# A state-space scan kernel: GpSimd's and ScalarE's side work in another order, and the residual added by an identity product of TensorE

### What does this kernel compute?

```python
def mamba_block(x, ip_w, cw, cb, xp_w, dtp_w, dtp_b, A_log, Dp, op_w):
    xz = jnp.einsum('bsd,ed->bse', x, ip_w)
    xi, z = jnp.split(xz, 2, axis=-1)
    conv = causal_depthwise_conv(xi, cw) + cb       # 4 taps
    xi = jax.nn.silu(conv)
    dt, Bm, Cm = jnp.split(jnp.einsum('bse,fe->bsf', xi, xp_w), [DR_, DR_ + DS_], axis=-1)
    dt = jax.nn.softplus(jnp.einsum('bsr,er->bse', dt, dtp_w) + dtp_b)
    dA = jnp.exp(dt[..., None] * -jnp.exp(A_log))   # 16 states
    dBu = dt[..., None] * Bm[:, :, None, :] * xi[..., None]
    # per token: h = dA * h + dBu ; y = sum over states of h * C
    y = scan(dA, dBu, Cm) + xi * Dp
    y = y * jax.nn.silu(z)
    return jnp.einsum('bse,de->bsd', y, op_w)
for l in range(4):
    h = h + mamba_block(rmsnorm(h, norm_w[l]), ...)
```

### Which lines change?

On GpSimd the three softplus products move from slots 11, 12 and 13 to 13, 13 and 14, and the product for state 10 from slot 12 to 13. On ScalarE the norm moves from slot 3 to 4 behind a square, `bc_ev`, `spread`, `decay_of_dt` and the first square come one slot earlier, the lead waits for the first square alone, and a layer's new vectors are made ahead of slot 9's side work. On TensorE the second dt product follows the first in slot 9. The residual is no longer added by VectorE: TensorE adds hT through an identity product into the bank of the out projection, and ScalarE copies the bank to hT in slot 5. The softplus functions, the scans, their products and the buffers stay.

```diff
--- before.py
+++ after.py
@@ -250,9 +250,10 @@
                 else:
                     pe.wait_ge(s["res"], n)
                 for i in range(HALF):
-                    mm = pe.matmul(F[1][:, used(n):TOK], wo[layer(n) % 2][:, i, :], yz[:, i, used(n):],
-                                   start=(i == 0), stop=(i == HALF - 1))
-                mm.then_inc(s["out_mm"], 1)
+                    pe.matmul(F[1][:, used(n):TOK], wo[layer(n) % 2][:, i, :], yz[:, i, used(n):],
+                              start=(i == 0), stop=False)
+                pe.matmul(F[1][:, used(n):TOK], ident[:], hT[:, n % NB, used(n):],
+                          start=False, stop=True).then_inc(s["out_mm"], 1)
 
             def before(n):
 
@@ -263,8 +264,7 @@
                     4: lambda: out_mm(n - 1) if n else None,
                     6: lambda: xi_mm(n + 2, 0) if far else None,
                     7: lambda: xi_mm(n + 2, 1) if far else None,
-                    9: lambda: (bc_mm(n + 2), dt_mm(n + 2, 0)) if far else None,
-                    11: lambda: dt_mm(n + 2, 1) if far else None,
+                    9: lambda: (bc_mm(n + 2), dt_mm(n + 2, 0), dt_mm(n + 2, 1)) if far else None,
                 }
 
             wdt_mm(0)
@@ -358,6 +358,12 @@
                 act.wait_ge(s["z_mm"], n * 2 + (h + 1))
                 a(sz[n % 2][:, h, used(n):], F[1 - h][:, used(n):TOK], ACT.Copy).then_inc(s["zraw"], 1)
 
+            def keep(n):
+
+                act.wait_ge(s["out_mm"], n + 1)
+                t = used(n)
+                a(hT[:, n % NB, t:], F[1][:, t:TOK], ACT.Copy).then_inc(s["res"], 1)
+
             def squares(n, which):
                 act.wait_ge(s["u"], n + 1)
                 after(act, s["ratio"], n * (NQ - 1))
@@ -365,7 +371,7 @@
                     a(sqr[i][:], u[n % 2][:], ACT.Square, bias=shifts[:, i:i + 1]).then_inc(s["sqr"], 1)
 
             def lead(n):
-                act.wait_ge(s["sqr"], n * NQ + NQ)
+                act.wait_ge(s["sqr"], n * NQ + 1)
                 a(sqr[0][:], sqr[0][:], ACT.Identity, bias=shifts[:, NQ:NQ + 1], scale=LOG1P_LEAD).then_inc(s["lead"], 1)
 
             def decay(n, i):
@@ -389,17 +395,17 @@
                     0: lambda: square(n + 2) if far else None,
                     1: lambda: copy_z(n + 1, 0) if more else None,
                     2: lambda: copy_z(n + 1, 1) if more else None,
-                    3: lambda: norm(n + 2) if far else None,
-                    4: lambda: squares(n + 1, (1,)) if more else None,
-                    5: lambda: squares(n + 1, (2,)) if more else None,
+                    3: lambda: squares(n + 1, (1,)) if more else None,
+                    4: lambda: norm(n + 2) if far else None,
+                    5: lambda: (keep(n - 1) if n else None, squares(n + 1, (2,)) if more else None),
                     6: lambda: squares(n + 1, (3,)) if more else None,
                     7: lambda: lead(n + 1) if more else None,
                     8: lambda: silus(n + 2 if far else None, n + 1) if more else None,
-                    10: lambda: bc_ev(n + 2) if far else None,
-                    11: lambda: spread(n + 2, 0) if far else None,
-                    12: lambda: spread(n + 2, 1) if far else None,
-                    13: lambda: decay_of_dt(n + 2) if far else None,
-                    14: lambda: squares(n + 2, (0,)) if far else None,
+                    9: lambda: bc_ev(n + 2) if far else None,
+                    10: lambda: spread(n + 2, 0) if far else None,
+                    11: lambda: spread(n + 2, 1) if far else None,
+                    12: lambda: decay_of_dt(n + 2) if far else None,
+                    13: lambda: squares(n + 2, (0,)) if far else None,
                 }
 
             nc.scalar.preload_act_table_set("natural_log_exp_and_others")
@@ -428,11 +434,12 @@
                         decay(n, i + 1)
                     elif n + 1 < STEPS:
                         decay(n + 1, 0)
-                    if i in todo:
-                        todo[i]()
                     if i == 9 and new_layer(n):
                         layer_vectors(new_layer(n))
                         wdt_ev(new_layer(n))
+                    if i in todo:
+                        todo[i]()
+            keep(STEPS - 1)
 
         @block.vector
         def _(dve):
@@ -481,19 +488,12 @@
                 t = used(n)
                 v.tensor_tensor(yz[:, :, t:], PY[:, :, t:TOK], sz[n % 2][:, :, t:], ALU.mult).then_inc(s["yz"], 1)
 
-            def residual(n):
-                dve.wait_ge(s["out_mm"], n + 1)
-                t = used(n)
-                h = hT[:, n % NB, t:]
-                v.tensor_tensor(h, h, F[1][:, t:TOK], ALU.add).then_inc(s["res"], 1)
-
             def amid(n):
 
                 more, far = n + 1 < STEPS, n + 2 < STEPS
                 return {
                     0: lambda: gate(n - 1) if n else None,
                     5: lambda: normed(n + 2) if far else None,
-                    6: lambda: residual(n - 1) if n else None,
                     9: lambda: log1p(n + 1) if more else None,
                 }
 
@@ -519,7 +519,6 @@
                     if i not in BY_POOL:
                         cmul(n, i)
             gate(STEPS - 1)
-            residual(STEPS - 1)
 
         @block.gpsimd
         def _(gp):
@@ -563,13 +562,24 @@
             conv_weights(0)
             for part in range(3):
                 softplus(0, part)
+            def beside(n):
+
+                more = n + 1 < STEPS
+                return {
+                    3: lambda: multiply(n, 1),
+                    6: lambda: multiply(n, 4),
+                    9: lambda: multiply(n, 7),
+                    13: lambda: (softplus(n + 1, 0) if more else None, multiply(n, 10),
+                                 softplus(n + 1, 1) if more else None),
+                    14: lambda: softplus(n + 1, 2) if more else None,
+                }
+
             for n in range(STEPS):
+                todo = beside(n)
                 for i in range(NS):
                     make_dbu(n, i)
-                    if i - 2 in BY_POOL:
-                        multiply(n, i - 2)
-                    if 11 <= i < 14 and n + 1 < STEPS:
-                        softplus(n + 1, i - 11)
+                    if i in todo:
+                        todo[i]()
                     if i == 7 and new_layer(n):
                         conv_weights(new_layer(n))
```

### What does the profiler show before the change?

The page is one execution under the profiler, slowest core; times in us unless marked ns, Lnnn a source line. Parts: engine busy times, 40 slices in busy tenths (PEclk is TensorE's granted clock), DMA queues, the critical chain, the costliest instruction groups (busy, mean ns, idle before and its releaser), DMA issues. The chain is left out here.

```text
span 4833.8 us, 60981 instructions
## 1 busy us (share of the span) xinstructions
PE 4234.3 (88%) x18792; PEld 2778.4 (57%) x18792; DVE 3557.1 (74%) x4593; ACT 3080.5 (64%) x6924; POOL 2954.8 (61%) x2190
## 2 busy tenths in 40 slices
PE   6888888888888888877776999999999999999998
PEld 3455445554455555555554666777766467777664
DVE  4999999999999999999998565555556355555563
ACT  5666666666666666677775556666655366666553
POOL 4888888888888888888887233444423044444230
PEclk8999999999999999999998999999999999999999
DMA  4333333333343333333332000000000000000000
GB/s 145 134 131 127 130 127 137 129 132 132 127 139 131 132 127 127 131 143 136 133 138 92 18 0 16 1 1 1 1 7 0 18 16 1 1 1 1 7 0 18
DMA packets 88520, 361.81 MB, mean 75 GB/s; under 512 B 11424, under 2 KB 18496, under 8 KB 88224
## 3 DMA queue, kind: packets, MB, share of 16 engines
q1 hardware_dynamic: 88224, 358.23, 20.8%
HBM read 353.47 MB, written 4.72 MB: 74 GB/s over the span
## 5 line engine op out<-in xcount | busy, mean ns | idle before, releaser
L242 PE MATMUL banks<-st,ident 128*128 128x320 f32 (+1 forms) x4096 | 1333.9, 462 | 485.1 <-POOL st L558 268.1
L550 POOL TENSOR_TENSOR dbu<-dtx,Bb 128x640 f32<-128x640 f32 x1024 | 1555.0, 1548 | 0.2
L242 PEld LDWEIGHTS banks<-st,ident 128*128 128x128 f32 x4096 | 785.7, 202 | 976.2 <-DVE st L474 379.6
L382 ACT ACTIVATE banks<-dt,aneg 128x320 f32<-128x320 f32 x2048 | 1000.4, 521 | 524.2 <-DVE st L474 512.1
L466 DVE TENSOR_TENSOR_SCAN banks<-banks,dbu 128x641 f32<-128x641 f32 x768 | 1143.4, 1489 | 146.0 <-POOL dbu L550 86.2
L1260 POOL TENSOR_TENSOR pb_s<-pb_s,rc_s 128x512 f32<-128x512 f32 x512 | 521.3, 1039 | 703.1 <-DVE rc_s L1222 703.1
L474 DVE TENSOR_TENSOR st<-banks,Cb 128x640 f32<-128x640 f32 (+1 forms) x768 | 606.4, 790 | 57.8 <-DVE banks L466 0.5
L1217 DVE TENSOR_REDUCE nmx_s<-banks 128x2 f32<-128x512 f32 x512 | 317.8, 682 | 348.7 <-PE banks L1049 348.7
L1174 ACT ACTIVATE pb_s<-banks,nmx_s 128x256 f32<-128x256 f32 x1024 | 469.4, 484 | 112.7 <-DVE nmx_s L1217 112.7
L558 POOL TENSOR_TENSOR st<-st,Cb 128x640 f32<-128x640 f32 (+1 forms) x256 | 376.3, 1470 | 226.4 <-DVE st L466 225.0
L1228 DVE COPY pT_s<-banks 128x512 f32<-128x512 f32 x512 | 341.3, 676 | 183.7 <-PE banks L1063 183.5
(11 more groups left out here) (147 smaller groups left out, 6367.3 us busy)
## 6 DMA issues: line engine op xcount, KB each, us to landing
Bb<-scratch SPq DMA_DIRECT2D x256, 640.0 KB, 3.8
Cb<-scratch SPq DMA_DIRECT2D x256, 640.0 KB, 3.8
scratch<-bcf SPq DMA_DIRECT2D x64, 40.0 KB, 3.4
hT<-in_xT SPq DMA_DIRECT2D x1, 2048.0 KB, 9.0
cwb<-in_cw SPq DMA_DIRECT2D x8, 256.0 KB
out_xT<-hT SPq DMA_DIRECT2D x8, 256.0 KB, 2.1
wi<-in_wi SPq DMA_DIRECT2D x4, 256.0 KB
weights<-in_L_qT SPq DMA_DIRECT2D x1, 512.0 KB, 4.0
```

What stands on the lines that cost most here:

```text
L242: mm = pe.matmul(PY[:, h, used(n):TOK], ident[:], STH[i % RING][:, h, used(n):TOK], start=False, stop=(i == NS - 1))
L382: e = a(DAH[i % 2][:, h, :TOK], dt[n % 2][:, h, :], ACT.Exp, scale=aneg[layer(n) % 2][:, h, i:i + 1])
L550: gp.tensor_tensor(DBUH[i % RING][:, :, :TOK], dtx[n % 2][:], bcast(Bb[i // CHUNK][:, i % CHUNK, :], 1, HALF), ALU.mult).then_inc(s["dbu"], 1)
```

### How long did it take before?

| | before |
|---|---|
| time, median of 3 (lowest to highest) | 4833.95 us (4833.05 to 4834.81) |
| profiled execution, its own time / span | 4835.54 / 4833.8 us |
| PE busy | 4234.3 us (88%) |
| DVE busy | 3557.1 us (74%) |
| ACT busy | 3080.5 us (64%) |
| POOL busy | 2954.8 us (61%) |

### What happened to the run time?

Change in run time: -0.55%.

The changed kernel took 4804.73 us (median; 4802.99 to 4813.73) against 4833.95 us: a ratio of 0.9945, with a 95% interval of 0.9935 to 0.9956, so 0.55% faster, or 29 us. The forecast was 4716 us, 118 us less than before, with a range of 4665 to 4780; the measured time lies above it.

A forecast was written before the change was run, and what follows sets the result against it. The prediction took VectorE in its program order to bound the state-space stage. Gains of 0.44, 1.1 and 0.3 us, 1.85 us a step, times 64 steps took 118 us off 4834, giving 4716 us, range 4665 to 4780.

The forecast's parts named there:

- the one on GpSimd: GpSimd, slot 11: with softplus after dbu 13, its 2.48 us stand for the ratio no longer makes scans 13 and 14 wait.
- the dbu waits: VectorE's scans waiting for GpSimd's dbu: 1.1 of 1.4 us a step was to go.
- the decay: VectorE's scans waiting for ScalarE's decay: 0.3 of 0.6 us a step was to go, a square taking the norm's place.
- the residual: The residual addition leaves VectorE's path: 0.44 us a step gained.
- the gate: VectorE's gate waiting for TensorE: the 0.6 us wait was to stay.
- The way to slower that the prediction named: State 10's multiply and TensorE's dt product hold back four state buffers, or ScalarE's copy delays decay 7: about 4875 us.

### Why was the prediction wrong?

The change was forecast at 4716 us and measured 4804.73: the direction was right, the gain of 118 us came out as 29.

The main cause: once GpSimd stopped waiting for the ratio, its products (dbu) ran beside VectorE's second and third ratio products. In the two kernels with GpSimd's new order and no other wait, these two took 2.02 us each on average instead of 0.85, 150 us over the 64 steps, about as much as the removed waits had cost. With a single added wait that keeps GpSimd from starting state 12's dbu before the ratio is done, and the changed kernel otherwise as it is, the two took 0.85 us again and the kernel 4709.56 us.

The step that failed is the one on GpSimd. It said that GpSimd stood 2.48 us a step waiting for the ratio, and that "with the softplus after dbu 13, that product is ready by about 2019.6, before the ratio's consumer starts, and the waits should nearly vanish". The scans' waits for dbu did vanish, from 86.2 to 2.5 us. What the step put at nothing was the price: it took VectorE's instructions to be of fixed length whatever GpSimd does meanwhile. Term by term, over 64 steps, the forecast had 70 us for the dbu waits, 19 for the decay, 28 for the residual and nothing for the gate or the ratio products; the changed kernel had 83.7, 45.0, 18 (the residual's worth when moved alone), 20.3, and 150 us lost in the ratio products.

The kernel before already held both lengths. VectorE's ratio products at the very start of its run, while GpSimd stood idle, and then over the whole run (duration in ns: shortest/median/longest):

```profile
L454 DVE SCALAR_TENSOR_TENSOR ratio<-sqr,ratio x2: 826/826/826, 50.1 to 50.9; 128x640 f32<-128x640 f32 x2
L454 DVE SCALAR_TENSOR_TENSOR ratio<-sqr x1: 826/826/826, 49.2 to 49.2; 128x640 f32<-128x640 f32 x1
...
L454 DVE SCALAR_TENSOR_TENSOR ratio<-sqr,ratio x128: 824/825/2043, 50.1 to 2597.1; 128x640 f32<-128x640 f32 x128
L454 DVE SCALAR_TENSOR_TENSOR ratio<-sqr x64: 826/1701/1719, 49.2 to 2594.6; 128x640 f32<-128x640 f32 x64
```

The first product took 826 ns alone and 1701 in the median step, where a dbu was running at its start. The second took 2.04 us in three steps in which GpSimd was late and made dbu 11 beside it; otherwise GpSimd stood, and it took 0.82.

- The ratio products read both inputs from SBUF. The gate, the state products and the scans read one input from PSUM, and GpSimd's work did not lengthen them: a state product of 128x640 took 0.82 us, and a scan 1.48 to 1.49, whether GpSimd was running or not. Nor is it the kind of instruction: the norm's product (hn, line 444 of the kernel before), of the ratio's kind but with one input in PSUM, took 0.52 to 0.55 us in all 64 steps, nearly always beside GpSimd at work.
- The Trainium skill, page "SBUF — State Buffer", section "Who interferes with whom", says that a VectorE instruction with two SBUF inputs contends with a GpSimd instruction that reads SBUF, and one with at most one SBUF input outside the 2-port modes does not; the trace agrees on both, though no run moved an input to try it. The same page's section "SBUF: two separate sides" calls it an exclusive lock held for the whole instruction. That would put one whole product of GpSimd, 1.54 us, between two of VectorE's of 0.82, 2.36 us from start to start; the trace has 2.08, with the starts of the two engines in turn, so the turns are there but overlap by 0.28 us of each pair, and which part overlaps no run shows.
- The residual was sized at 0.44 us a step by its duration. Alone it brought 18 us, not 28, since the addition had half filled a gap behind the scan.
- The scans' wait for ScalarE's decay was to halve; it went from 59.8 to 14.8 us, the 14.8 being one wait at the start. ScalarE's own waits for TensorE went with it: for the norm's mean from 84.7 to 4.7 us, for the dt product from 191.9 to 2.1. The change moved both at once, and how much each brought was not tried.
- The gate's wait for TensorE was to stay and fell from 42.6 to 21.9 us. With GpSimd's old order in the changed kernel it is 57.6, so it hangs on when the last states arrive; why by so much was not tried.
- GpSimd's new order is where the forecast and the outcome differ. Alone on the kernel before it made it 94 us slower, 4928.67 us; taken out of the changed kernel it left 4797.88 us, 7 us faster than with it. Of the 88 us between these two effects the scans' wait for the decay makes 69 by the rows: the new order raised it by 51.0 us in the kernel before, where ScalarE stands behind a late dt product, and lowered it by 17.6 with the rest of the change in place. The gate makes 19.
- That the kernel with the added wait came to 4709.56 us, 6 us from the forecast, is partly chance: by the rows it gains 28 us less than forecast on the dbu waits and 10 less on the residual, and 51 more on the decay and the gate.
- The way to slower that the prediction named, a full ring of state buffers or a late copy by ScalarE, did not show: the scans' waits for ScalarE fell, and no wait of VectorE's state products shows.

### What carries over to other kernels?

Before removing an engine's idle time, look at what the other engines run meanwhile, and read each instruction's duration both with that engine at work and with it idle: one shape with two durations in the same trace can be contention whose price stands there already. Here an engine's wait was doing useful work. Kept where it had been, behind dbu 11, with the softplus products moved behind dbu 13, it turned 29 us into 124. Size a removed instruction by the distance between its neighbours' starts, not by its own duration.

### What did the runs show of the hardware?

A product of 128x640 f32 elements on VectorE with both inputs in SBUF takes 0.82 us while GpSimd stands and 2.04 us while GpSimd multiplies tiles of the same size out of SBUF back to back; GpSimd's own product beside it takes 2.12 us instead of 1.54, and its mean over all its dbu rises from 1548 to 1619 ns. ScalarE's and TensorE's work beside the same products changed nothing in them (853 ns with it and without). The profile counts the lost time as busy on both engines: GpSimd's total rose from 2954.8 to 3030.7 us and VectorE's from 3557.1 to 3671.0 us in a kernel that does the same work, less an addition.
